# Attention over a group of points: shared neighbour rows in the second product, both heads of a pair in one strip

## What was changed

Three things change together. (1) The second product goes over the 12 shared sorted positions of a group, taken as differences to the group's first centre, plus 2 rows that hold the first centre minus the second and minus the third one; the weight of these 2 rows is a constant 0 or 1 per output row. That makes 14 rows, padded to 16, for a head, so both heads of a pair share one strip of 32 rows, and `weigh` writes 30 columns for a pair where it wrote 60. The array `shared` holds these rows for both heads of a pair, the turning round is done for each head by itself (16 transposes of 64 rows in place of 8 of 128), and the weights `e` are 12 columns for a head (one reciprocal for all) in 8 blocks of 32 in place of 16. `u_out` moves both heads in one instruction. The scores keep `d` as stationary operand and take `shared` as moving one. The softmax's mask of own rows (`rr_own`) is gone. (2) The differences have three slots, made two steps ahead, and are free again after the turning round. (3) Weighing, moving, convolving and the maxima come one step earlier in each engine's order, there are 3 drain steps, and the points of a group lie in rising order.

```diff
+HALF = 16
+SLOTS = 3
+SHARED = GROUPS * 32 + HALF
+DRAIN = 3
...
-WARM_UP_DRAIN = ((4,4,4,20), (4,4,4,10))
+WARM_UP_DRAIN = ((4,4,20), (4,4,10))
...
-                      ("d", (2, PAIRS, GROUPS * 32), F16), ("e", (2, TILES * HEADS, 32), F32),
+                      ("d", (SLOTS, PAIRS, GROUPS * 32), F16), ("shared", (SLOTS, PAIRS, SHARED), F16), ("e", (2, TILES * PAIRS, 32), F32),
...
-                def differences(t, slot, b):
-                    if base + t >= 2:
-                        pool.wait_ge(scores_ready, base + t - 1)
+                def differences(t):
+                    slot = t % SLOTS
+                    if base + t >= SLOTS:
+                        pool.wait_ge(differences_turned, base + t - SLOTS + 1 if t else base)
...
+                    n, at = GROUPS - first, start(t)
                     for g in range(PAIRS):
...
-                            over(G["centre_t"][:, 0, g, at:], [[GROUP, GROUPS - first], [-1, GROUP], [0, K]]), ALU.subtract)
+                            over(G["d"][:, slot, g, 32 * first:], [[32, n], [K, GROUP], [1, K]]),
+                            over(G["sorted_t"][:, 0, g, at:], [[GROUP, n], [1, GROUP], [1, K]]),
+                            over(G["centre_t"][:, 0, g, at:], [[GROUP, n], [1, GROUP], [0, K]]), ALU.subtract)
+                    pool.tensor_tensor(
+                        over(G["shared"][:, slot, 0, HALF + 32 * first:], [[SHARED, PAIRS], [32, n], [1, WINDOW]]),
+                        over(G["sorted_t"][:, 0, 0, at:], [[S_WIDTH, PAIRS], [GROUP, n], [1, WINDOW]]),
+                        over(G["centre_t"][:, 0, 0, at:], [[NPAD, PAIRS], [GROUP, n], [0, WINDOW]]), ALU.subtract)
                     ins = pool.tensor_tensor(
-                        over(G["d"][:, slot, 0, 32 * first + ROWS:], [[GROUPS * 32, PAIRS], [32, GROUPS - first], [1, WINDOW - K]]),
...
+                        over(G["shared"][:, slot, 0, HALF + 32 * first + WINDOW:], [[SHARED, PAIRS], [32, n], [1, GROUP - 1]]),
+                        over(G["centre_t"][:, 0, 0, at:], [[NPAD, PAIRS], [GROUP, n], [0, GROUP - 1]]),
+                        over(G["centre_t"][:, 0, 0, at + 1:], [[NPAD, PAIRS], [GROUP, n], [1, GROUP - 1]]), ALU.subtract)
                     ins.then_inc(differences_ready, 1)
...
                 def step(t, par, b):
-                    if t + 1 < ALL_STEPS:
-                        differences(t + 1, 1 - par, b)
                     if 1 <= t <= ALL_STEPS:
                         pool.wait_ge(weights_high, base + t)
-                        blocks = slice(0, tiles(t - 1) * HEADS)
...
+                    if t + 2 < ALL_STEPS:
+                        differences(t + 2)
+                differences(0)
+                differences(1)
                 steps(pool, step)
...
+            act.activation(over(G["e"][:, 0, 0, WINDOW:], [[HALF, 2 * TILES * HEADS], [1, GROUP - 1]]),
+                           over(masks[:, WINDOW:], [[0, 2 * TILES * HEADS], [1, GROUP - 1]]), ACT.Copy).then_inc(shift_rows_set, 1)
...
-                    if base + t >= 3:
-                        act.wait_ge(weighed, base + t - 2)
...
-                    blocks = slice(0, tiles(t) * HEADS)
+                    if base + t >= 2:
+                        act.wait_ge(weighed, base + t - 1)
+                    blocks = slice(0, tiles(t) * PAIRS)
                     act.activation(G["a_hi"][:, par, blocks], G["et"][:, par, blocks], ACT.Copy).then_inc(weights_high, 1)
...
-                    for hh in range(2):
-                        rows = slice(HEAD * hh, HEAD * (hh + 1))
-                        c0 = 2 * ROWS * TILES * q + ROWS * hh
-                        ins = act.activation(
-                            over(G["u"][rows, par, q, :], [[ROWS, STRIPS], [ROWS * STRIPS, tiles(t)], [1, ROWS]]),
-                            over(weighed_ps[rows, 0, c0:], [[512, STRIPS], [2 * ROWS, tiles(t)], [1, ROWS]]),
-                            ACT.Copy)
+                    ins = act.activation(
+                        over(G["u"][:, par, q, :], [[ROWS, STRIPS], [ROWS * STRIPS, tiles(t)], [1, ROWS]]),
+                        over(weighed_ps[:, 0, ROWS * TILES * q:], [[512, STRIPS], [ROWS, tiles(t)], [1, ROWS]]), ACT.Copy)
...
                 def step(t, par, b):
+                    if 3 <= t <= ALL_STEPS + 2:
+                        conv_out(t - 3)
+                    if 1 <= t <= ALL_STEPS:
+                        rounded(t - 1, 1 - par)
                     if t < ALL_STEPS:
                         turned_out(t)
-                    if t < ALL_STEPS:
                         exponentials(t)
                     if t == ALL_STEPS:
-                        rounded(t - 1, (t - 1) % 2)
                         act.activation(small[:, 15:16], eps[:], ACT.Sqrt)
-                    if 2 <= t <= ALL_STEPS + 1:
-                        u_out(t - 2, t % 2, 0)
-                    if 1 <= t < ALL_STEPS:
-                        rounded(t - 1, (t - 1) % 2)
-                    if 3 <= t <= ALL_STEPS + 2:
-                        conv_out(t - 3)
-                    if 2 <= t <= ALL_STEPS + 1:
-                        u_out(t - 2, t % 2, 1)
+                    if 1 <= t <= ALL_STEPS:
+                        u_out(t - 1, 1 - par, 0)
+                        u_out(t - 1, 1 - par, 1)
...
-                                                    G["d"][rows, par, q, c0:c0 + 32], G["d"][rows, par, q, c0 + 32 - WINDOW:c0 + 32],
+                                                    G["d"][rows, t % SLOTS, q, c0:c0 + 32],
+                                                    G["shared"][rows, t % SLOTS, q, HALF + c0:HALF + c0 + WINDOW],
...
-                    for tile in range(TILES):
-                        for q in range(PAIRS):
-                            o0 = PAIRS * P * tile + P * q
-                            ins = pe.transpose(turned_ps[:, 0, :].bitcast(F16)[:, o0:o0 + P],
-                                               G["d"][:, par, q, P * tile:P * (tile + 1)], ident16[:])
-                    ins.then_inc(differences_turned, 1)
+                    def heads_turned_out(hh):
+                        rows = slice(HEAD * hh, HEAD * (hh + 1))
+                        for tile in range(TILES):
+                            for q in range(PAIRS):
+                                o0 = PAIRS * P * tile + P * q + HEAD * hh
+                                c0 = P * tile + HALF * (1 - hh)
+                                ins = pe.transpose(turned_ps[:, 0, :].bitcast(F16)[:, o0:o0 + HEAD],
+                                                   G["shared"][rows, t % SLOTS, q, c0:c0 + P], ident16[rows, rows])
+                        return ins
+                    heads_turned_out(0).then_inc(first_heads_turned, 1)
                     pe.wait_ge(first_heads_scored, base + t + 1)
                     head_scores(1).then_inc(scores_ready, 1)
+                    pe.wait_ge(first_heads_turned, base + t + 1)
+                    heads_turned_out(1).then_inc(differences_turned, 1)
...
                                     rows = slice(32 * g, 32 * g + ROWS)
-                                    o0 = 2 * ROWS * (TILES * q + tile)
-                                    blk = HEADS * tile + 2 * q
-                                    ins = pe.matmul(weighed_ps[:, g, o0:o0 + 2 * ROWS],
+                                    o0 = ROWS * (TILES * q + tile)
+                                    blk = PAIRS * tile + q
+                                    ins = pe.matmul(weighed_ps[:, g, o0:o0 + ROWS],
                                                     G["dt"][rows, t % 3, tile, P * q:P * (q + 1)],
-                                                    G[a][rows, par, blk:blk + 2, 0:ROWS],
+                                                    G[a][rows, par, blk, 0:ROWS],
...
-                    if 3 <= t <= ALL_STEPS + 2:
-                        conv(t - 3, (t - 3) % 2, b, 0)
                     if 2 <= t <= ALL_STEPS + 1:
-                        weigh(t - 2, t % 2)
-                    if 3 <= t <= ALL_STEPS + 2:
-                        conv(t - 3, (t - 3) % 2, b, 1)
+                        conv(t - 2, par, b, 0)
+                    if 1 <= t <= ALL_STEPS:
+                        weigh(t - 1, 1 - par)
+                    if 2 <= t <= ALL_STEPS + 1:
+                        conv(t - 2, par, b, 1)
...
+                def weights(t):
+                    n = tiles(t) * HEADS
+                    dve.wait_ge(exponentials_ready, base + t + 1)
+                    dve.tensor_reduce(rs[:, t % 2, 0:n], block_scores(t, n), AX.X, ALU.add).then_inc(sums_ready, 1)
+                    dve.wait_ge(sums_ready, base + t + 1)
+                    dve.reciprocal(rr[:, t % 2, 0:n], rs[:, t % 2, 0:n]).then_inc(reciprocals_ready, 1)
+                    dve.wait_ge(reciprocals_ready, base + t + 1)
+                    if base + t >= 2:
+                        dve.wait_ge(weights_turned_ready, base + t - 1)
```

(105 more changed lines are left out.)

48 lines of the change are left out of this document (17 added, 31 removed).

## The computation

```python
# inds: the 10 neighbours of each point in a sorted order; 4 orders, 2 layers
def _get_graph_features(feats, inds_list, perm, W_lin, b_lin, k=K):
    B, N, C = feats.shape                      # N = 1024, C = 64, K = 10
    center = feats[:, :, None, :]
    gather = jax.vmap(lambda f, idx: f[idx])
    per_method = []
    for inds in inds_list:
        neigh = gather(feats, inds)
        gf = jnp.concatenate([jnp.broadcast_to(center, (B, N, k, C)), neigh - center], axis=-1)
        per_method.append(gf)
    allf = jnp.stack(per_method, axis=-1)
    allf = allf[..., perm]
    total = 2 * C * M_METHODS
    x = allf.reshape(B * N, k, total)
    x16 = x.astype(jnp.float16).astype(jnp.float32)
    headdim = min(64, total)
    nheads = total // headdim
    qh = x16.reshape(B * N, k, nheads, headdim)
    scores = jnp.einsum('bihd,bjhd->bhij', qh, qh) / np.float32(np.sqrt(headdim))
    attn = jax.nn.softmax(scores, axis=-1)
    out = jnp.einsum('bhij,bjhd->bihd', attn, qh).reshape(B * N, k, total)
    fused = out @ W_lin.T + b_lin
    return fused.reshape(B, N, k, 128)
...
g1 = _get_graph_features(f0, inds_list, perm1, W_lin1, b_lin1)
h1 = jnp.einsum('oc,bnkc->bonk', W_conv1, g1)
h1 = _lrelu(_instance_norm(h1, (2, 3)))
feats1 = h1.max(axis=-1)                       # a second layer does the same on feats1
```

## The kernel as it stood

| | before |
|---|---|
| median of three runs | 438.85 us (437.86 to 439.46) |
| the profiled execution's own time | 443.02 us |
| span of its slowest core, from the first to the last instruction | 441.2 us |
| spans of its eight cores | 431.3 to 441.2 us |
| busy: TensorE, VectorE, ScalarE, GpSimd | 341.1, 301.5, 263.4, 179.8 us |
| the differences of both layers (line 488) lie between | 85.1 and 348.4 us |

### Its profile

How to read it: one execution, slowest core, us unless ns; L and a number is a source line. 1 busy time by engine, 2 the same in 40 slices (tenths; PEclk the granted TensorE clock), 3 DMA queues, 4 the chain that set the end, 5 groups by cost and what they waited for, 6 DMA issues and landing times.

```text
span 441.2 us, 18173 instructions; the slowest of 8 cores (431.3 to 441.2 us)
## 1 busy us (share of the span) xinstructions
PE 341.1 (77%) x8045; PEld 196.1 (44%) x8045; DVE 301.5 (68%) x879; ACT 263.4 (60%) x500; POOL 179.8 (41%) x201
## 2 busy tenths in 40 slices
PE   0221069788888889987997967988998879998996
PEld 0221058645445445443595434554454433434443
DVE  5989998447899879996604525787877755646263
ACT  2137163338999889996412465998999982115241
POOL 2065040246766767751003545676776610102000
PEclk9999999989999989998999868998999999999997
DMA  6300123740000000000235995000000000005030
GB/s 124 97 0 3 28 74 58 133 126 4 4 4 4 3 4 3 5 4 1 36 65 161 311 299 188 5 4 4 4 4 4 29 1 1 0 1 192 1 97 6
DMA packets 15438, 23.11 MB, mean 52 GB/s; under 512 B 4128, under 2 KB 7680, under 8 KB 15360
## 3 DMA queue, kind: packets, MB, share of 16 engines
q1 hardware_dynamic: 13552, 20.60, 16.9%
q10 hardware_dynamic: 1808, 1.35, 1.5%
HBM read 19.77 MB, written 0.08 MB: 45 GB/s over the span
## 4 chain that ended last, share of the span: by engine, by line
PE 44%; DVE 23%; ACT 11%; issue 10%; POOL 8%; DMA 2%; SPq 0%; DVEq 0%; ACTq 0%; POOLq 0%
PE weighed_ps L891 5%; PE conv_ps L981 5%; POOL work L488 4%; PE conv_ps L880 4%; PE scores_ps L928 4%; PE conv_ps L991 4%; PE turned_ps L940 4%; PE weighed_ps L1074 3%; PE weighed_ps L965 3%; ACT work L697 3%; ACT work L661 3%; POOL work L506 2%; DVE rr_own L1526 2%; DVE work L1545 2%; DVE w_qkv L1320 2%
## 5 line engine op out<-in xcount | busy, mean ns | idle before, releaser
L488 POOL TENSOR_TENSOR work<-work 128x480 f16<-128x480 f32 (+1 forms) x88 | 89.8, 1041 | 60.7 <-DVE work L1454 57.6
L697 ACT ACTIVATE work<-weighed_ps 64x480 f32<-64x480 f32 (+1 forms) x176 | 98.3, 558 | 19.2 <-PE weighed_ps L965 17.9
L506 POOL TENSOR_TENSOR work<-work 128x512 f16<-128x512 f32 (+1 forms) x44 | 51.2, 1164 | 83.3 <-ACT work L661 83.3
L981 PE MATMUL conv_ps<-work,w_nb 128*128 128x480 f32 (+1 forms) x88 | 49.4, 646 | 12.8 <-ACT work L715 12.3
L647 ACT ACTIVATE work<-turned_ps 128x1024 f16<-128x1024 f16 (+1 forms) x44 | 44.6, 1014 | 18.3 <-PE turned_ps L940 17.2
L1516 DVE TENSOR_REDUCE mx<-scores_ps 128x16 f32<-128x192 f32 (+1 forms) x44 | 15.5, 353 | 55.2 <-PE scores_ps L928 55.1
L991 PE MATMUL conv_ps<-work,w_nb 128*128 128x480 f32 (+1 forms) x88 | 48.2, 630 | 0.0
L928 PE MATMUL scores_ps<-work 64*32 64x12 f16 x2816 | 34.6, 166 | 12.3 <-issue 12.3
L965 PEld LDWEIGHTS weighed_ps<-work 30*128 30x128 f16 x2784 | 26.4, 94 | 30.7 <-issue 30.6
L928 PEld LDWEIGHTS scores_ps<-work 64*32 64x32 f16 x2816 | 24.9, 91 | 26.7 <-issue 19.4
L467 POOL TENSOR_SCALAR w_qkv<-work,kcol 128x896 bf16<-128x896 f32 (+2 forms) x8 | 19.7, 2477 | 39.6 <-DVE kcol L1308 22.3
(11 more groups left out here) (273 smaller groups left out, 578.5 us busy)
## 6 DMA issues: line engine op xcount, KB each, us to landing
w_qkv<-w_q SPq DMA_DIRECT2D x2, 2048.0 KB, 19.6
marks_area<-w_o SPq DMA_DIRECT2D x2, 2048.0 KB, 24.0
work<-key_scratch SPq DMA_DIRECT2D x4, 512.0 KB, 5.7
work<-feats SPq DMA_DIRECT2D x32, 64.0 KB, 2.4
w_up_area<-w_a SPq DMA_DIRECT2D x1, 2048.0 KB, 11.2
w_qkv<-w_a SPq DMA_DIRECT2D x1, 2048.0 KB, 9.3
w_qkv<-w_k SPq DMA_DIRECT2D x1, 1024.0 KB, 8.5
w_qkv<-w_v SPq DMA_DIRECT2D x1, 1024.0 KB, 11.9
```

What stands on the lines that cost most here:

```text
L488: pool.tensor_tensor(over(G["d"][:, slot, g, 32 * first:], [[32, GROUPS - first], [K, GROUP], [1, K]]), over(G["sorted_t"][:, 0, g, at:], ...
L506: pool.tensor_tensor(G["a_lo"][:, 1 - par, blocks], G["et"][:, 1 - par, blocks], G["a_hi"][:, 1 - par, blocks], ALU.subtract).then_inc(wei ...
L697: ins = act.activation(over(G["u"][rows, par, q, :], [[ROWS, STRIPS], [ROWS * STRIPS, tiles(t)], [1, ROWS]]), over(weighed_ps[rows, 0, c0: ...
L981: pe.matmul(to, w_nb[:, L, 0, :], G["u"][:, par, 0, 0:n * K], start=True, stop=False)
```

## Expected

The prediction took ScalarE as nearest to full before, and TensorE and GpSimd together as setting the step after, near 4.4 us. 438.85 less 16 (steps) less 2.5 (drains) gave 420.4; it predicted 420.5 us, range 411 to 431.

## Timing with the edit

The kernel now needs 2.7% less time.

The changed kernel took 431.52 us (median of four executions, 425.46 to 434.88) against 438.75 us (median of four, 437.86 to 439.46) before. The ratio of the others to the kernel before is 0.9733, with a 95% interval of 0.9666 to 0.9800, so about 427.0 us (0.9733 x 438.75). The profiled execution took 428.51 us. Its cores spread from 412.9 to 426.7 us, wider than before (431.3 to 441.2).

What follows compares the result with a forecast made beforehand.

Steps and rivals of the forecast that it cites:

- ScalarE is nearest to being full and loses 1.4 us a step: Layer one's loop of steps: ScalarE, busy 4.43 us a step, falls to 3.0 through two moves for four and narrower rounding.
- TensorE and GpSimd set the step at 4.4 us: Loop of steps: TensorE stays near 4.2 us, GpSimd rises to 3.9 to 4.2; with some stalls a step takes near 4.4.
- 44 steps save 16 us: Steps of both layers: 0.44 us less over 44 steps is 19 us, counted as 16.
- one drain step less in each layer gives 2.5 us: Drain at each layer's end: one step fewer saves 1 to 1.5 us per layer, together 2.5 us.
- one step of lag is too short for the softmax's chain, 5.1 us a step: Scores to weighing: if the chain overruns one step, TensorE stands still, adding 11 us, about 450 us; slower had chance 0.05.

## Looking back

### Why the prediction was right about the time and wrong about where it came from

The prediction was 420.5 us with a range of 411 to 431 us. Measured were 431.5 us as the median of all executions, 0.5 us above the range, and 427.0 us by the ratio, inside it. The direction and the main cause were right, the point estimate was 6.5 to 11 us too low, and the terms of its sum were off both ways: the steps gave less than forecast, the drains more.

**The main cause** is that ScalarE takes both heads of a pair out of PSUM in one instruction. The four moves of 64 rows at 562 ns a step became two of 128 rows at 570 ns. With this alone undone the kernel took 453.9 us, 3.5% more than before the change, and most steps 4.97 us in place of 4.13, the length of a loop from ScalarE's moves through the convolution and the weighing back to the moves; with it undone under the old order of the pipeline the median core's span rose from 416.7 to 444.4 us. With the moves kept and the weights' turning round, rounding and remainder made as wide as before, it took 429.4 us, not to be told from the changed kernel. The Trainium skill states in "ScalarE: Activation LUTs", section "What ACT_TABLE_LOAD costs", that an activation of 128 rows with immediate scale and bias costs 186 ns + 0.833 ns for each element of a row; for 480 elements that gives an estimate of 586 ns. The trace agrees with 570 ns for 128 rows. For 64 rows it has 562 ns, so that half the rows saved next to nothing.

**Forecast: ScalarE is nearest to being full and loses 1.4 us a step.** Right: it went from 4.4 to 3.1 us of work a step (3.0 was forecast). Its wait in the chain is gone.

**Forecast: TensorE and GpSimd set the step at 4.4 us.** Half right. TensorE's own 4.13 us is the step wherever nothing disturbs it. GpSimd has 4.1 us of work in layer one; 3.9 to 4.2 were forecast, though the forecast's own terms add up to 3.8 to 4.0 (3.48 + 0.9 less 0.4 to 0.55). But the mean step was 95.8 / 21 = 4.6 us in layer one and 106.9 / 21 = 5.1 us in layer two.

**Forecast: 44 steps save 16 us.** This is the step that failed. The steps of layer one got 6.1 us shorter and those of layer two not at all (106.8 and 106.9 us on the median core). I took a stretch in the middle of layer one for all 44 steps, and never looked at the start of a layer. In layer one the last fifteen of 21 intervals between steps went from 73.8 to 65.2 us, 0.57 us a step and more than the 0.44 forecast, but the first six grew from 28.0 to 30.4. In layer two the last fifteen went from 71.9 to 67.4 us and the first six from 34.7 to 39.8, which cancels. Two things lie in the first six. One is the fill matmuls, products on TensorE in the first three steps that nobody reads: without them the first six took 27.8 and 37.3 us. The other is the loading of 10 MB of weights at the start of layer two: with the loads put behind the twelfth step the first six took 26.0 us, and the long steps went to the loads' new place (6.3 to 10.5 us each on one core). A loop whose step is TensorE's own work has no slack in which fills, the gaps beside the loads or a low clock could hide.

**Forecast: one drain step less in each layer gives 2.5 us.** Mis-sized the other way: the two drains got 13.7 us shorter. The two dropped steps are 5.3 us of it. The other 8.4 stay when four drain steps are put back, so they come from the shorter work in a drain step, about half of them from the moves: with four drain steps and four moves the drains took 34.2 us, with two moves 30.1. An example from before the change: in layer one's drain on one core TensorE waited 2.4 us for the convolution's move, which stood behind two of the four moves and a table load of 1.28 us.

**Forecast, as the strongest way to end slower: one step of lag is too short for the softmax's chain, 5.1 us a step.** It did not come. With the new order and the old product nearly every step did take 5.21 us, and the kernel 448.6 us, but through another loop: four moves, the convolution's move, rounding, remainder and weighing. That the two figures are close is luck. This loop is what the two moves open.

**Luck in the total.** The time came near the forecast because misses offset each other: the steps gave 10 us less than the 16 counted, the drains 11 us more than the 2.5 (both against an execution of the kernel before that was itself some 5 us long), and slow single cores, for which the sum had no term, took some 5 us of the gain back.

**What the three parts are worth.** Product and order together give some 17 us on the median core: 433.7 us (the middle of 19 executions of the kernel before, 432.1 to 435.9) against 415.9 and 417.4. The product in the new order is worth 27 us (444.3 to 417.4), the new order with the old product costs 11 us (433.7 to 444.3, and 2.5% of the time), and the new order with the new product gives nothing (416.7 without it, 417.4 with it): 5.3 us won in the drains are lost again in the steps. The three slots and VectorE's new order were in every variant of the new product and weren't tried alone, nor was the 30-column product apart from the shared rows.

**Why 17 us on the median core are only 12 in the time.** The time is the slowest core's. Before the change the slowest core was 1.0 to 5.2 us above the median one (19 executions), after it 7.7 and 9.3 us. After the change TensorE sets the step, so a core with a lower clock has nowhere to hide it: at 0.918 one core's steps of layer two took 116.1 us, at 0.974 another's 104.6. Before, the spread in that stretch was 104.7 to 108.9 us. The slowest core lost its time in one piece of layer two, long after the loads:

```profile
280.00:295.00 15.00, 13.48 (x460) 7.98 (x459) 10.19 (x27) 9.67 (x19) 13.21 (x18) 1.00 0.02 3
297.00:325.00 28.00, 28.00 (x603) 13.61 (x601) 13.12 (x34) 13.16 (x26) 15.01 (x20) 0.50 0.01 3
```

From 297 to 325 us its granted clock was 0.50, the lower of its two levels (1.2 of 2.4 GHz), TensorE was busy all the time, and a step took 6.68 us in place of 4.14. In the 15 us before, at full clock, TensorE had been busy 13.48 us. That the fuller TensorE causes the lower clocks is not shown.

### What to carry to other kernels

Count an engine's instructions by rows used as well as by elements: two moves of 64 rows cost nearly twice one of 128 (562 ns each against 570), and a layout that lets one instruction serve both halves is worth its added work elsewhere (here a new operation of 0.9 us a step on GpSimd). Before shortening a software pipeline's lag, write down every loop that has to close within one step, the one through a single accumulator too; the new order alone cost 2.5%. And forecast each stretch by its own rows: one quiet window stood here for two layers, though one of them has its weights loaded on top.

### What the runs showed of the hardware

- VectorE makes f16 marks of 128x1024 in layer one while GpSimd subtracts. On core 7 a mark took 460 to 474 ns where no GpSimd instruction ran and 790 ns on average where one did; GpSimd's subtraction of 128x480 took 1.04 us alone and 1.24 us beside a mark. Both engines pay when they meet, and the change made them meet more often: 29 of 84 such subtractions after it, one of 84 before. The Trainium skill says in "SBUF — State Buffer", section "Who interferes with whom", that such a scalar operation of VectorE in a two-port mode and GpSimd share a port pair, and one blocks the other for a whole instruction; the traces agree in that both are longer where they overlap.
- While the weights were loaded, single instructions kept their length (the same subtraction took 1.03 us on core 3) and the gaps between them grew; TensorE stood up to 3.6 us with no releaser in the profile. The Trainium skill says in the same section of "SBUF — State Buffer" that DMA never contends with a compute engine for SBUF ports. The kept length of the instructions agrees; what holds the engines is not settled here.
- At a granted clock of 0.50 a step of the changed kernel took 6.68 us, at full clock 4.13 to 4.14.
- The length of a step in a closed loop was stable to 0.01 us: 5.20 to 5.22 us with the old product in the new order, 4.97 to 4.98 us with four moves in the new one, for most steps of layer one.
